# Position attention with two PSUM banks for scores and four for transposed scores

**Profiler page.** The page is one execution under the profiler, slowest core; times in us unless marked ns, Lnnn a source line. Parts: engine busy times, 40 slices in busy tenths (PEclk is TensorE's granted clock), DMA queues, the critical chain, the costliest instruction groups (busy, mean ns, idle before and its releaser), DMA issues. The chain is left out here.

```text
span 2443.4 us, 49445 instructions
## 1 busy us (share of the span) xinstructions
PE 2167.6 (89%) x15501; PEld 1026.0 (42%) x15501; DVE 1805.8 (74%) x5650; ACT 1285.6 (53%) x2651; POOL 645.4 (26%) x700
## 2 busy tenths in 40 slices
PE   5466799859999984999999999999999985999998
PEld 4455557625555541233333333333333332555554
DVE  6899436567888865877777777777777736888875
ACT  6655245323333321777777777777777762333332
POOL 3433112113334332221111222221121101343433
PEclk8788899979999995999999999999999996999999
DMA  7000000020000001111111111111111101000000
GB/s 214 1 0 0 0 1 1 30 107 0 0 0 0 0 2 40 45 42 38 45 42 46 46 45 44 41 42 39 45 41 46 46 2 36 26 17 26 17 26 26
DMA packets 87015, 77.22 MB, mean 32 GB/s; under 512 B 32446, under 2 KB 77214, under 8 KB 86190
## 3 DMA queue, kind: packets, MB, share of 16 engines
q1 hardware_dynamic: 86838, 75.00, 10.3%
HBM read 49.21 MB, written 25.73 MB: 31 GB/s over the span
## 5 line engine op out<-in xcount | busy, mean ns | idle before, releaser
L1307 DVE CUSTOM_DVE_ANT_0 b_biased<-b_s_ps,b_bias_tab 128x512 bf16<-128x512 f32 x1024 | 666.0, 688 | 212.8 <-PE b_s_ps L1439 190.9
L1211 ACT ACTIVATE b_probsT<-b_t_ps,b_s_unscale 128x512 f32<-128x512 f32 x1024 | 646.1, 683 | 244.5 <-PE b_t_ps L1459 238.5
L1725 ACT ACTIVATE part_f<-experts__f,gscaled_f 128x256 f32<-128x256 f32 x512 | 214.6, 470 | 447.1 <-PE experts__f L1953 447.1
L1953 PE MATMUL experts__f<-w_hi_f,xT_hi_f 128*128 128x512 f16 x1024 | 391.1, 382 | 0.0
L1953 PE MATMUL experts__f<-w_lo_f,xT_hi_f 128*128 128x512 f16 x1024 | 391.1, 382 | 0.0
L1953 PE MATMUL experts__f<-w_hi_f,xT_lo_f 128*128 128x512 f16 x1024 | 390.9, 382 | 0.0
L1680 POOL TENSOR_TENSOR pair_f<-part_f 128x512 f32<-128x512 f32 x128 | 168.0, 1313 | 453.7 <-ACT part_f L1725 453.7
L1476 PE MATMUL b_o_ps<-b_probsT,b_v_sb 128*32 128x512 f32 x2048 | 272.8, 604 | 15.8 <-DVE b_o_tok L1338 13.7
L1150 POOL TENSOR_TENSOR b_parts<-b_xn,b_zero 128x512 f16<-128x512 f32 x64 | 67.1, 1049 | 819.1 <-ACT b_xn L1195 660.6
L1832 DVE SCALAR_TENSOR_TENSOR acc_f<-experts__f,gscaled_f,acc_f 128x256 f32<-128x256 f32 x384 | 185.8, 484 | 103.3 <-PE experts__f L1953 91.7
L1439 PE MATMUL b_s_ps<-b_k_stacks,b_q_stacks 48*128 48x512 f16 x1024 | 203.0, 393 | 32.6 <-DMA b_k_stacks<-b_probsT 22.0
(11 more groups left out here) (203 smaller groups left out, 3305.1 us busy)
## 6 DMA issues: line engine op xcount, KB each, us to landing
b_q_stacks<-b_q_parts SPq DMA_DIRECT2D x384, 32.0 KB, 1.8
b_k_stacks<-b_k_parts SPq DMA_DIRECT2D x384, 32.0 KB, 1.8
xres<-in_x_dram SPq DMA_DIRECT2D x16, 512.0 KB, 4.2
b_q_parts<-b_parts SPq DMA_DIRECT2D x32, 256.0 KB, 2.0
b_k_parts<-b_parts SPq DMA_DIRECT2D x32, 256.0 KB, 2.0
out_dram<-xres SPq DMA_DIRECT2D x16, 512.0 KB, 2.9
b_bias_tab<-b_ext SPq DMA_DIRECT2D x1, 4352.0 KB, 13.9
w_f<-in_few_dram SPq DMA_DIRECT2D x2, 2048.0 KB
```

The lines of the kernel that those rows point to most:

```text
L1211: act.activation(probsT[:, kt, 2 * hp + e, :], bank(t_ps, e, t)[:, :], ACT.Exp, scale=s_unscale[:, 0:1]).then_inc(exp_done, 1)
L1307: dve.tensor_tensor_reduce(out=biased[:, t % 2, e, :], in0=bank(s_ps, e, t)[:, :], in1=bias_tab[:, window * S:(window + 1) * S], scale=1.0 ...
L1725: act.activation(part[:, j % 2, e - 4, :], main[n][:, h * D:(h + 1) * D], ACT.Copy, scale=gscaled[:, par, j, e:e + 1]).then_inc(scalar_fre ...
L1953: ins = pe.matmul(main[n][:, :], xs[:, par, j, k, :], ws[:, k, n * 512:(n + 1) * 512], start=(m == 0), stop=(m == 3 * KD - 1))
```

**Timings so far.**

| | before |
|---|---|
| time, median of three runs | 2448.47 us |
| the profiled execution's own time | 2445.14 us |
| its span in the trace | 2443.4 us |
| PE, busy | 2167.6 us (89%) |
| DVE, busy | 1805.8 us (74%) |
| ACT, busy | 1285.6 us (53%) |
| POOL, busy | 645.4 us (26%) |

**Computes.**

```python
qkv = x @ W_in + b_in
q, k, v = jnp.split(qkv, 3, axis=-1)          # 16 heads of width 16
scores = jnp.einsum('bhqd,bhkd->bhqk', q, k) / jnp.sqrt(jnp.float32(d))
attn = jax.nn.softmax(scores + bias, axis=-1) # bias from rel_emb, h x s x s
out = jnp.einsum('bhqk,bhkd->bhqd', attn, v)
return out @ W_out + b_out                    # x = layernorm of the residual
```

**Modification.** Scores get two banks, one for each head, used by every slot. Transposed scores get four, two for each head, used by turns. The waits follow: the score matmul of head e of slot T waits until VectorE has read head e of slot T-1, and the transposed scores of a slot wait until ScalarE has read both heads of the slot two before.

```diff
-        s_ps = [ctx.enter_context(nc.psum_tensor(f"b_s_ps{n}", [P, S], F32)) for n in range(3)]
-        t_ps = [ctx.enter_context(nc.psum_tensor(f"b_t_ps{n}", [P, S], F32)) for n in range(3)]
+        s_ps = [ctx.enter_context(nc.psum_tensor(f"b_s_ps{n}", [P, S], F32)) for n in range(2)]
+        t_ps = [ctx.enter_context(nc.psum_tensor(f"b_t_ps{n}", [P, S], F32)) for n in range(4)]
...
         def bank(ps, e, t):
-            return ps[0] if e == 0 else ps[1 + t % 2]
+            return ps[e] if ps is s_ps else ps[2 * (t % 2) + e]
...
-                    need(pe, max_done, T * 2 - 1)
                     for e in range(2):
+                        need(pe, max_done, T * 2 - 1 + e)
                         rows = slice(HALF * e, HALF * e + R_CLIP)
                         pe.matmul(bank(s_ps, e, t)[:, :], ...).then_inc(s_done, 1)
...
-                    need(pe, exp_done, V * 2 - 1)
+                    need(pe, exp_done, V * 2 - 2)
                     for e in range(2):
                         rows = slice(HALF * e, HALF * e + R_END)
                         pe.matmul(bank(t_ps, e, t)[:, :], ...)
```

**Forecast.** TensorE was taken to bound position attention. Second-head waits of 46 us, cut to two thirds (31 us), less 3 us for the relaxed wait, added 28 us to 2448.5: 2476 us, range 2452 to 2502.

**Effect.** Slower: a run takes 1.4% more time than it did.

The changed kernel takes 2479.84 us (median of four runs, 2478.18 to 2483.39) against 2447.74 us for the kernel before on the same chip: 32.1 us more, a ratio of 1.0135 with a 95% interval of 1.0123 to 1.0147. The prediction was 2476 us.

What follows compares the result with a forecast made beforehand.

Steps and rivals of the forecast that it cites:

- That TensorE is the limit, and that a wait on it delays everything behind: Position attention: matmul records fill nearly the whole stretch; in-order TensorE idles only 31.0 us ahead of score matmuls, 900-1900 us.
- That relaxing the transposed scores' wait frees next to nothing, some 3 us: Transposed scores no longer wait for the previous slot's first exponential; TensorE idled 0.0 us there, so 3 us allowed.
- The step from three traced slots to 46 us: Second score matmul's wait for VectorE: 0.01, 0.06 and 0.20 us late, mean 0.09, over 512 slots gives 46 us.
- less a third: Second score matmul's lateness does not all add up over the slots: two thirds of 46 us taken, 31 us.
- That a delayed slot spares the next one part of its wait: Score matmuls: a delayed slot gives VectorE time, so the next waits less; two thirds of the lateness kept, 31 us.
- The strongest way to the other side: TensorE runs ahead in short slots, feeds VectorE earlier, 8.7 us of waits go: 2440 us; faster by over 0.2%: 0.07.

**Why the prediction was right.**

The kernel became 32.1 us slower (2447.74 to 2479.84 us, ratio 1.0135), and the main cause is the second score matmul's wait. With two banks for scores, the second head has a single bank, and its matmul must wait until VectorE has read that bank in the slot before; TensorE, which limits this stage, stands still behind it. With the three and three banks left as they were and only this wait tightened, the kernel took 2481.44 us, 34.4 us more than before: the whole loss.

**That TensorE is the limit, and that a wait on it delays everything behind.** This held, but for slots in which TensorE had to wait further on anyway. The score matmuls' busy time rose by 51.7 us as pairs that had run side by side were parted, the stretch from first to last score matmul grew by 39.2 us, and VectorE's idle time for scores rose from 190.9 to 223.7 us. In a traced slot the second matmul started at 1422.34 us, 0.61 us after the first, and the transposed scores, which do not use the bank it waited for, started at 1422.35. The Trainium skill says, in "TensorE: Matmul & The Clock Gate", section "The mechanism", that matmuls start and end strictly in the order of the program; the starts in this slot agree. The slot itself took 2.84 us as before, since TensorE now waited 0.58 us less in it for VectorE's normalised output; the next slot, 0.13 us late and without such slack, grew from 1.88 to 2.01 us.

**That relaxing the transposed scores' wait frees next to nothing, some 3 us.** This held: its idle time went from 3.5 to 0.4 us, all of it after the last score matmul. With the score half of the change alone the kernel took 2482.83 us, too near the 2479.84 of the whole change for the times to tell them apart. A fourth bank where TensorE hardly waits for one has nothing to give.

**The size.** The step from three traced slots to 46 us, less a third, less 3 for the relaxed wait, gave 28 us; 32.1 were measured. The total was near by luck, since errors offset each other. The sum took the lateness as the end of VectorE's read less the start of the pair, and left out the signal between them: the matmul started 0.06 us after the read's end. Reckoned over all 511 slots of the trace before, and not over three, that lateness adds up to 48.6 us without the signal, close to the 46 by a lucky choice of slots (197 have none, some 0.55 us), and to 69.4 us with it. After the change the second matmuls started 57.5 us late in all, in 231 slots, where the forecast had 31 us. What brought the loss back down is a term that the sum lacked: TensorE, arriving later, waited 13.7 us less in three places, 7.0 for VectorE's normalised output, 5.0 for ScalarE's copy of it and 1.7 for exponentials ahead of the weighing. Such slack sat in the idle column of the trace before, and could have been read there. The 3 us for the relaxed wait were right, at 3.1 us of idle time. 57.5 - 13.7 - 3.1 = 40.7 us is near the 38.2 us by which the profiled execution's span grew; the medians of four runs lie 32.1 us apart.

**That a delayed slot spares the next one part of its wait.** This was argued ahead, and the traces bear it out in kind. Of the 69.4 us that the slots of before would have been late with the signal counted, 57.5 came, so that about a sixth was spared and not a third; this is an estimate, as it takes the slots of before to stay as they were. The sparing lies where it was argued: in every second slot, mostly those that follow a late one, the second matmuls that would have come over 0.02 us late fell from 144 to 26, and in the others only from 209 to 205. With both matmuls of a pair behind the late wait, so that VectorE's first reduction is delayed as well, the kernel took 2508.27 us, 61.3 us more than before.

**The strongest way to the other side, 2440 us by TensorE running ahead.** It did not come: idle time of the score matmuls for VectorE rose, from 10.3 to 13.4 us.

**Two rivals were excluded.** It is not the wait instruction: a second wait of the same value, always met already, gave 2445.59 us against 2447.02 (ratio 0.9996, interval 0.9986 to 1.0005). It is not the banks as such, since the tightened wait alone, with the old banks, gives the loss (2481.44 us).

**What to carry to other kernels.**

When buffers are moved from one queue to another, look at the engine that sets the pace, and at what it waits for on each side. Idle time says what a further buffer can give (3.5 us here), but not what the loss of one costs: for that, compare in the timeline the moment at which the consumer lets go of the buffer with the moment at which the producer uses it again. Do it over all slots and not over a few: here the producer started ahead of the release in 314 of 511 slots, by up to 0.55 us, so a buffer that never showed as a wait was carrying the stage. Add the signal's own time to that comparison, and subtract the waits further on that a later arrival will no longer meet: here they took back 13.7 us.

**What the runs showed of the hardware.**

- Two matmuls on different halves of the array's rows (48 of rows 0 to 63 and 48 of rows 64 to 127) ran wholly side by side, a pair in 0.39 us where one takes 0.39, even with a met wait between them. When the second of a score pair starts late, the transposed pair behind it, on the same halves, is parted as well, though it has no wait of its own: the score pair at 1424.57 us took 0.52 us and the transposed pair at 1424.80 took 0.51, each of its matmuls 0.23 us behind the score matmul on its own half. Over the span the busy time of the transposed pairs rose by 37.8 us, from 195.9 to 233.7. The Trainium skill says, in "TensorEngine Tiling (Array Packing)", section "Key Properties", that different tiles work independently and in parallel; the trace agrees. That each half carries the lateness on is read from these starts; no run tests it alone.
- From the end of VectorE's read to the start of the matmul that waited for it, 0.06 us; from the start of a pair of score matmuls to VectorE's start on the result, 0.58 us.
- A wait already met, ahead of 512 matmuls, changed the time by -1.4 us, within the interval.
